# Delta-rule attention with routed experts: weight column written by ScalarE, gating split into choosing and weighing, new query places

## The chip, the cores and the metric

The kernel runs on one core of one Trainium2 chip. A core has five engines that run their own instruction lists and meet through semaphores: TensorE (PE in the profile; PEld is its weight load), VectorE (DVE), ScalarE (ACT), GpSimd (POOL) and SyncE (SP, which issues DMAs). The metric is the time of one execution on the device in microseconds; lower is better.

## The reference, cut to what matters

Eight sequences of 1024 tokens with 256 features are normalised; then two branches are computed from the same tokens. One is a gated delta-rule recurrence over 16 heads of 16 by 16 state, the other a layer of eight experts of which each token uses two. Their product is added to the input.

```python
def step(S, inp):                       # 128 (sequence, head) pairs, 1024 steps
    qt, kt, vt, at, bt = inp
    err = vt - jnp.einsum('bij,bi->bj', S, kt)
    S = at[:, None, None] * S + bt[:, None, None] * (kt[:, :, None] * err[:, None, :])
    return (S, jnp.einsum('bij,bi->bj', S, qt))

gates = softmax(xf @ gate_w)            # 8192 tokens, 8 experts
topw, topi = top_k(gates, 2)
topw = topw / sum(topw)
combine = sum(topw[:, :, None] * one_hot(topi, 8), axis=1)
h = gelu(_ln(xf @ w1[e] + b1[e]));  y[e] = h @ w2[e] + b2[e]
out = _ln(sum_e(combine[:, e] * y[e]) + xf)
x = x + s * silu(out)                   # s: the recurrence, normed, gated, @ Wo
```

## The kernel before

The 1024 steps are cut into eight blocks of 128 (`tau`), a block into 32 chunks of four steps. All 128 (sequence, head) pairs lie on the partitions, and the state is in PSUM. VectorE runs the recurrence: per block `prepare`, 32 times `chunk`, then `finish`. For each chunk `q_prod` (L1481) writes the state times the queries into a ring of four buffers, two chunks to a buffer; TensorE's `queries` (L643) sums such a buffer over one index into `q_ps`, and ScalarE's `takes` (L842) copies the sums to SBUF. There are 128 such query sums, 16 to a block, in one PSUM buffer: query k+1 waits for ScalarE's copy of query k, and the product that goes into the buffer of query k waits until TensorE has read it. `finish` needs the sixteenth copy of its block (L1527).

TensorE, ScalarE and GpSimd meanwhile go through four stages. Units: 20 for each of eight token blocks (projections, convolution, gates; L582 and L629), with the logits of the router at the head of each block. Scatter: VectorE, after block 1, makes the gating (which two experts, their weights) and the dispatch (a position for each token and choice); then GpSimd, for 64 groups of 128 tokens, copies the two weights of a token beside the two copies of its row (`rowpair`, L1103) and sends the rows to their places in DRAM with two indirect DMAs (L1106). The rows come from SP's loads (L440), in a ring of four. Experts: 39 tiles of 512 rows, worked in 78 halves; a half ends with two groups of matmuls closed by L731. Last stage: for 64 groups GpSimd gathers the two expert rows (L1129), scales and adds (L1135 to L1160), ScalarE makes the norm and SiLU, TensorE the output projection (L757).

The order on each engine is as written. Where TensorE and ScalarE stop for query sums is told by tables of numbers at the head of the file: `Q_UNITS` (after unit number n, up to query m), `Q_SCATTER` (queries during the scatter), `Q_HALVES` (after half n), `Q_LAST` and `Q_TILES` (in the last stage, for TensorE and for ScalarE). `G_STORE5`, `G_HEADS7` and `G_STORE6` say after which group SP stores or loads a block of the recurrence in the last stage.

In the gating, `shifted` is logits less their largest, `sel` marks the two chosen experts, `expd` is ScalarE's Exp of `shifted`, `comb` the normed weights. `gating(hf)` treats a quarter of the groups: L1251 to L1261 choose, L1263 to L1266 weigh. `dispatch` begins with a copy (L1272) that releases TensorE's prefix sums over `sel`, and L1276 waits for them.

## Time and profile before

| | before |
|---|---|
| median of 3 runs | 2852.01 us (2846.75 to 2855.87) |
| the profiled execution | 2870.31 us, its span 2868.6 us |
| VectorE busy | 2633.5 us (92% of the span) |
| TensorE busy | 2007.5 us (70%) |
| GpSimd busy | 1138.5 us (40%) |
| ScalarE busy | 1058.3 us (37%) |

The profile is one execution; its times are a little above the median of the others. A group of instructions is shown with its count, busy time and the mean of one in ns; what stands in brackets or behind a bar is the time that the engine was idle just before, and the instruction that ended that idle time. Shares of busy time are an average over the stages; what ends last in a stage is read from the waits and from the instructions in order of time.

### The profile page before, as it was taken

What the parts mean: (1) busy time and instruction counts of PE and PEld (TensorE: products, weight loads), DVE (VectorE), ACT (ScalarE), POOL (GpSimd) and SP (SyncE); (2) the same over time, 40 slices, a digit from 0 to 9 for tenths busy, and PEclk for the clock granted to TensorE, in tenths of its full rate; (3) what the DMA queues carried; (4) which work ended last, traced back from release to release, by engine and by line L of the source; (5) the groups of instructions that cost most, each with busy time, mean ns of one, the idle gap of its engine ahead of it and who ended that gap; (6) DMA issues with size and microseconds to landing.
All of it is one profiled execution on the core that took longest, in us unless ns stands there. A gap on an engine that the chain in (4) does not pass through costs nothing.

```text
span 2868.6 us, 35550 instructions
## 1 busy us (share of the span) xinstructions
PE 2007.5 (70%) x11430; PEld 1346.8 (47%) x11430; DVE 2633.5 (92%) x4255; ACT 1058.3 (37%) x2669; POOL 1138.5 (40%) x1260
## 2 busy tenths in 40 slices
PE   2979999999930447789998999889931445314442
PEld 1434665456610445457765677557730344304442
DVE  7188898999989999999989899899969999999995
ACT  4545344544110003455545545455422332222320
POOL 5141012200008871511133111321169887898742
PEclk9989999999965678899999999999975677656776
DMA  7458422322213663233322422233143544334311
GB/s 179 138 170 283 155 78 74 97 91 78 74 42 96 193 209 112 69 99 107 114 78 89 156 83 71 89 104 135 53 100 78 144 98 91 70 81 96 79 35 46
DMA packets 287202, 303.47 MB, mean 106 GB/s; under 512 B 31860, under 2 KB 264088, under 8 KB 282792
## 3 DMA queue, kind: packets, MB, share of 16 engines
q1 hardware_dynamic: 262440, 267.56, 30.2%
q0 software_dynamic: 24576, 33.64, 5.7%
q8 instruction: 91, 1.49, 0.2%
q14 instruction: 95, 0.78, 0.1%
HBM read 170.87 MB, written 130.24 MB: 105 GB/s over the span
## 4 chain that ended last, share of the span: by engine, by line
PE 52%; DVE 25%; POOL 11%; issue 5%; ACT 3%; DMA 3%; SPq 1%; ACTq 0%; POOLq 0%; DVEq 0%
PE q_ps L643 11%; PE y_ps L729 9%; PE t_ps L582 9%; PE h_ps L582 8%; PE h_ps L702 7%; POOL xs_scratch L1106 4%; DVE work L1461 4%; DVE d_ps L1452 3%; DVE work L1447 3%; DVE prod_q L1481 3%; ACT xT L886 2%; PE t_ps L712 2%; PE h_ps L704 2%; POOL svar L1115 2%; PE x_ps L686 1%
## 5 line engine op out<-in xcount | busy, mean ns | idle before, releaser
L643 PE MATMUL q_ps<-prod_q,ident 128*128 128x128 f32 x4096 | 584.5, 311 | 413.6 <-DVE prod_q L1481 402.1
L643 PEld LDWEIGHTS q_ps<-prod_q,ident 128*128 128x128 f32 x4096 | 566.5, 224 | 442.9 <-DVE prod_q L1481 418.6
L1115 POOL TENSOR_SCALAR svar<-ssq 128x1 f32<-128x1 f32 x156 | 88.7, 568 | 760.2 <-ACT xhl L895 758.5
L1461 DVE TENSOR_TENSOR work<-work 128x512 f32<-128x512 f32 x512 | 381.7, 745 | 0.5
L1481 DVE TENSOR_TENSOR prod_q<-d_ps,qg 128x1024 f32<-128x1024 f32 x256 | 311.3, 1216 | 46.7 <-PE q_ps L643 46.7
L1447 DVE TENSOR_TENSOR work<-d_ps,wu 128x512 f32<-128x512 f32 x512 | 350.8, 685 | 0.3
L1452 DVE TENSOR_REDUCE d_ps<-work 128x32 f32<-128x512 f32 x512 | 350.0, 684 | 0.3
L1466 DVE TENSOR_REDUCE delta<-work 128x128 f32<-128x512 f32 x512 | 345.3, 674 | 0.3
L729 PE MATMUL y_ps<-wp,passing 128*128 128x256 f32 x1248 | 309.2, 391 | 0.6 <-ACT passing L912 0.6
L842 ACT ACTIVATE work<-q_ps 128x128 f32<-128x128 f32 x128 | 35.5, 277 | 707.5 <-PE q_ps L643 677.5
L1129 POOL DMA_INDIRECT row_flat<-ys_scratch,posi x128 | 241.9, 1889 | 55.1 <-DMA row_flat<-xn_scratch 18.2
L582 PE MATMUL t_ps<-xT,wp 128*128 128x512 f16 x1152 | 263.1, 386 | 0.0
L582 PE MATMUL h_ps<-xT,wp 128*128 128x512 f16 x1152 | 261.2, 384 | 0.0
L702 PE MATMUL h_ps<-wp,xT 128*128 128x512 f16 x936 | 241.5, 396 | 13.1 <-ACT xT L886 12.9
L729 PEld LDWEIGHTS y_ps<-wp,passing 128*128 128x128 f32 x1248 | 224.2, 190 | 43.4 <-issue 9.6
L1471 DVE SCALAR_TENSOR_TENSOR d_ps<-d_ps,gq,delta 128x128 f32<-128x128 f32 x512 | 180.8, 353 | 0.3
L1032 POOL TENSOR_TENSOR stat<-stat,minus_half 128x1 f32<-128x1 f32 x64 | 52.4, 820 | 315.3 <-ACT stat L781 315.3
L582 PEld LDWEIGHTS t_ps<-xT,wp 128*128 128x128 f16 x1152 | 112.6, 99 | 134.0 <-issue 7.5
L582 PEld LDWEIGHTS h_ps<-xT,wp 128*128 128x128 f16 x1152 | 111.6, 98 | 131.3 <-issue 5.0
L1106 POOL DMA_INDIRECT xs_scratch<-row_flat,posi x128 | 148.0, 1156 | 37.5 <-issue 19.6
L757 PE MATMUL y_ps<-wo_sb,wp 128*128 128x256 f32 x128 | 46.8, 502 | 163.0 <-ACT xT L975 104.5
L912 ACT ACTIVATE passing<-t_ps,ecol_sb 128x256 f32<-128x256 f32 x312 | 150.6, 566 | 11.5 <-PE t_ps L712 11.2
(228 smaller groups left out, 3462.8 us busy)
## 6 DMA issues: line engine op xcount, KB each, us to landing
qkv_scratch<-passing SPq DMA_DIRECT2D x96, 256.0 KB, 2.5
kqv<-qkv_scratch SPq DMA_DIRECT2D x24, 1024.0 KB, 9.0
xs_scratch<-zeros SPq DMA_DIRECT2D x39, 514.0 KB, 4.3
xT<-xs_scratch SPq DMA_DIRECT2D x39, 514.0 KB, 5.0
wp<-w_scratch SPq DMA_DIRECT2D x39, 512.0 KB
wp<-in_w SPq DMA_DIRECT2D x39, 512.0 KB
ys_scratch<-row_flat SPq DMA_DIRECT2D x78, 256.0 KB, 2.5
row_flat<-xh_scratch SPq DMA_DIRECT2D x128, 128.0 KB, 2.7
```

Source lines behind the costliest of these rows:

```text
L582: last = nc.tensor.matmul(out_, a_, b_, start=(n == 0 and i == 0), stop=(n == of - 1 and i == 2))
L643: last = nc.tensor.matmul(q_ps[:, 0:QG * DH * CH].rearrange("p (k x) -> p k x", k=QG), ident[:, :], src[:, :, i, :], start=i == 0, stop=i ...
L702: nc.tensor.matmul(h_ps[:, c, :], xt_e[:, sl, j, h, r], w1_sb[:, sl, wh, j, :], start=j == 0 and i == 0, stop=False)
L729: nc.tensor.matmul(y_ps[:, c, :], act_sb[:, u % 2, m, c * P:(c + 1) * P], w2_sb[:, sl, m, :], start=m == 0, stop=False)
L1106: G.indirect_dma_start(xs_dram, bass.IndirectOffsetOnAxis(posi[:, a, g:g + 1], 0), rowpair[:, sl, a, :], None).then_inc(scat_s[sl], 16)
L1129: G.indirect_dma_start(f_in(g), None, ys_dram, bass.IndirectOffsetOnAxis(posi[:, a, g:g + 1], 0), compute_op=ALU.add).then_inc(ga_s[sl], 16)
L1447: at_w[h] = step(V.tensor_tensor(pw[h], bc_mid(st[h], CH), wu[:, n, :, 0:DH].rearrange("p (o c) i -> p o c i", o=1).broadcast_to(CJI), ALU ...
L1452: at_v[h] = step(V.tensor_reduce(vh[h], pw[h], AX, ALU.add))
L1461: at_o[h] = step(V.tensor_tensor(po[h], kg[:, n, :, :].rearrange("p (o i) c -> p o i c", o=1).broadcast_to(JIC), bc_mid(uj[:, n, h * HJ:(h ...
L1466: at_d[h] = step(V.tensor_reduce(dl[h], po[h], AX, ALU.add))
L1471: at_s[h] = step(V.scalar_tensor_tensor(out=st[h], in0=st[h], scalar=gq[:, n, CH - 1:CH], in1=dl[h], op0=ALU.mult, op1=ALU.add))
L1481: V.tensor_tensor(dst, last_of(state.rearrange("p j i -> p i j"), CH), qg[:, n, :, :].rearrange("p i (o c) -> p i o c", o=1).broadcast_to( ...
```

## The change

The copies of the weight column leave GpSimd: ScalarE writes both weights of a group with one instruction, as soon as the ring's buffer is free, and GpSimd's two indirect DMAs wait for that. ScalarE's query copies in the scatter get places of their own between these writes (`Q_ROWS`); before, they ran down freely there.

`gating` is cut in two. `choose` keeps the comparisons; three quarters may be chosen when six of the eight logits blocks are there, the fourth after the eighth. `weigh` then does Exp's share, sum, reciprocal and product once for all groups. The copy that releases the prefix sums stands between the two. ScalarE's Exp is one instruction over all groups, after the fourth `choose` has begun.

All query tables have new numbers (of `Q_TILES`, which follows `Q_LAST`, and of the rest of the tables nothing is shown). Before, the queries after half 77 end at 93 and `Q_LAST` begins with 96 after group 0; after the change 96 stands at half 74. SP's three places in the last stage go from 4, 11 and 36 to 1, 6 and 30. The core of the diff:

```diff
-Q_UNITS = {49: 1, 50: 2, 53: 3, 58: 4, 61: 5, 62: 6, 64: 7, 66: 8, 68: 9, 70: 10, 71: 11, 76: 12, 80: 13, 82: 14, 83: 15, 84: 16,
...
-Q_SCATTER = 44
-Q_HALVES = {0: 45, 1: 46, 2: 48, 14: 49, 15: 50, 16: 51, 17: 52, 18: 53, 19: 54, 20: 55, 21: 56, 22: 57, 23: 58, 24: 59, 25: 61, 26:
-     62, 27: 64, 40: 65, 41: 66, 42: 67, 43: 68, 44: 69, 45: 71, 46: 72, 47: 73, 48: 74, 49: 75, 50: 76, 51: 77, 52: 78, 53:
-     80, 65: 81, 66: 82, 67: 83, 68: 84, 69: 85, 70: 86, 71: 87, 72: 88, 73: 89, 74: 90, 75: 91, 76: 92, 77: 93}
-Q_LAST = {0: 96, 10: 97, 12: 98, 13: 99, 14: 100, 16: 101, 17: 102, 18: 103, 20: 104, 21: 105, 22: 106, 24: 107, 25: 108, 26: 109,
...
+Q_UNITS = {48: 1, 50: 2, 51: 3, 56: 4, 60: 5, 62: 6, 63: 7, 65: 8, 67: 9, 69: 10, 70: 11, 73: 12, 78: 13, 81: 14, 82: 15, 83: 16,
...
+Q_SCATTER = 40
+Q_ROWS = {29: 33, 34: 34, 39: 35, 44: 36, 49: 37, 54: 38, 59: 39}
+Q_HALVES = {1: 41, 2: 42, 3: 44, 4: 45, 5: 46, 6: 48, 17: 49, 18: 51, 19: 52, 20: 53, 21: 54, 22: 55, 23: 57, 24: 58, 25: 59, 26:
+     60, 27: 61, 28: 64, 39: 65, 40: 66, 41: 67, 42: 68, 43: 69, 44: 71, 45: 72, 46: 73, 47: 74, 48: 75, 49: 77, 50: 78, 51:
+     80, 62: 81, 63: 82, 64: 84, 65: 85, 66: 86, 67: 87, 68: 88, 69: 90, 70: 91, 71: 92, 72: 93, 73: 94, 74: 96}
+Q_LAST = {4: 97, 6: 98, 7: 99, 8: 100, 10: 101, 11: 102, 12: 103, 14: 104, 15: 105, 16: 106, 18: 107, 19: 108, 20: 109, 22: 110,
...
-            for hf in range(4):
-                act.wait_ge(s["gmax"], hf + 1)
-                r = slice(hf * HG, (hf + 1) * HG)
-                A(expd[:, r, :].rearrange("p b e -> p (b e)"), shifted[:, r, :].rearrange("p b e -> p (b e)"), ACT.Exp).then_inc(s["gexp"], 1)
+            act.wait_ge(s["gmax"], 4)
+            A(expd[:, :, :].rearrange("p b e -> p (b e)"), shifted[:, :, :].rearrange("p b e -> p (b e)"), ACT.Exp).then_inc(s["gexp"], 1)
+            act.wait_ge(s["pos_ready"], 1)
+            act.wait_ge(s["zero_out"], TILES * 16)
+            for g in range(NG):
+                sl = g % RING
+                if g >= RING:
+                    act.wait_ge(scat_s[sl], g // RING * 32)
+                A(rowpair[:, sl, :, D:D + 1].rearrange("p a o -> p (a o)"), wsel[:, :, g:g + 1].rearrange("p a o -> p (a o)"), ACT.Copy).then_inc(s["pair_w"], 1)
+                takes(Q_ROWS.get(g, 0))
...
                 pool.wait_ge(pair_in_s[sl], 32 * (g // RING + 1))
-                for a in range(2):
-                    G.tensor_copy(rowpair[:, sl, a, D:D + 1], wsel[:, a, g:g + 1]).then_inc(s["pair_w"], 1)
-                pool.wait_ge(s["pair_w"], 2 * g + 2)
+                pool.wait_ge(s["pair_w"], g + 1)
...
+            def weigh():
+                ex, cs = expd[:, :, :], csum[:, :]
+                dve.wait_ge(s["gexp"], 1)
+                go(V.tensor_tensor(ex, sel[:, :, :], ex, ALU.mult))
+                go(V.tensor_reduce(cs, ex, AX, ALU.add))
+                go(V.reciprocal(cs, cs))
+                go(V.tensor_tensor(comb[:, :, :], ex, last_of(cs, E), ALU.mult))
...
+                    dve.wait_ge(s["lg_free"], NB - 2)
+                    dve.wait_ge(s["tables_done"], 1)
+                    for hf in range(3):
+                        choose(hf)
                     dve.wait_ge(s["lg_free"], NB)
-                    dve.wait_ge(s["tables_done"], 1)
-                    for hf in range(4):
-                        gating(hf)
+                    choose(3)
+                    V.tensor_copy(delta[:, 0:1], delta[:, 0:1]).then_inc(s["sel_ready"], 1)
+                    dve.wait_ge(s["sel_ready"], 1)
+                    weigh()
                     dispatch()
```

Three places show what this does to the order. First ScalarE between the last unit (L824) and the first expert tile: Exp, then the twelve copies of query sums 33 to 44, then the first rows of the experts.

```order
L824 ACTIVATE passing<-t_ps 128x512 x2
L872 ACT_TABLE_LOAD
L872 ACTIVATE prod_q<-prod_q 128x128 x4
L842 ACTIVATE work<-q_ps 128x128 x12
L881 ACTIVATE w_slot<-xT 128x4
```

The same place after the change, down to the first copy of a query sum (L843) and the next weights.

```order
L825 ACTIVATE passing<-t_ps 128x512 x2
L871 ACT_TABLE_LOAD
L871 ACTIVATE prod_q<-prod_q 128x512
L880 ACTIVATE row_flat<-wsel 128x2 x30
L843 ACTIVATE work<-q_ps 128x128
L880 ACTIVATE row_flat<-wsel 128x2 x5
```

The four Exp have become one, and query copies now stand behind 30 and then each 5 of the new weight writes.

Second, VectorE at the end of the gating, from the last quarter's last choosing step to the wait for the prefix sums. In the names `prod_q` is the buffer that `expd`, `shifted` and the sums share.

```order
L1261 TENSOR_SCALAR sel<-sel 128x128
L1263 TENSOR_TENSOR prod_q<-sel,prod_q 128x128
L1264 TENSOR_REDUCE csum<-prod_q 128x16
L1265 RECIPROCAL csum<-csum 128x16
L1266 TENSOR_TENSOR comb<-prod_q,csum 128x128
L1272 COPY csum<-csum 128x1
L1273 MEMSET prod_q 128x512
L1274 MEMSET prod_q 128x8
L1276 COPY prod_q<-y_ps 128x512
```

The same place after the change:

```order
L1269 TENSOR_SCALAR sel<-sel 128x128
L1570 COPY delta<-delta 128x1
L1275 TENSOR_TENSOR prod_q<-sel,prod_q 128x512
L1276 TENSOR_REDUCE csum<-prod_q 128x64
L1277 RECIPROCAL csum<-csum 128x64
L1278 TENSOR_TENSOR comb<-prod_q,csum 128x512
L1284 MEMSET prod_q 128x512
L1285 MEMSET prod_q 128x8
L1287 COPY prod_q<-y_ps 128x512
```

The releasing copy (L1272, now L1570) has moved ahead of the weighing steps, which are there once, for all groups, and no longer in each quarter.

Third, TensorE at the end of the expert halves. Before, a query sum (one row is 16 matmuls; the trace counts 32 passes) follows the last half, and three more follow the first output projection (L757) of the last stage.

```order
L731 MATMUL y_ps<-brow,ones 128x256
L643 MATMUL q_ps<-prod_q,ident 128x128 x16
L757 MATMUL y_ps<-wo_sb,wp 128x256 x2
L643 MATMUL q_ps<-prod_q,ident 128x128 x48
L757 MATMUL h_ps<-wo_sb,wp 128x256 x2
```

After the change the last two sums of that block stand behind half 74, at the rows below, and halves 75 to 77 and five projections follow before the next one.

```order
L732 MATMUL y_ps<-brow,ones 128x256
L644 MATMUL q_ps<-prod_q,ident 128x128 x32
L687 MATMUL x_ps<-ident,xT 128x128 x8
L713 MATMUL t_ps<-ident,passing 128x128 x8
L703 MATMUL h_ps<-wp,xT 128x512 x6
L705 MATMUL h_ps<-brow,ones 128x512
```

Queries 94 to 96 have moved from the last stage into the halves.

## Rows read from the trace of the kernel before

**Rows 1.** Waits of VectorE: waiting line, releaser, us in total, times, longest.

```profile
DVE prod_q L1481 <- PE q_ps L643: 46.7, 4, 21.4
DVE work L1527 <- ACT work L842: 43.7, 5, 21.3
```

**Rows 2.** VectorE in order of time: start, us, instruction, idle before and releaser.

```profile
475.98 2.48 DVE L1527 TENSOR_TENSOR work<-work,wu 128x2048 f32<-128x2048 f32 x1 [6.29 <-ACT work L842]
...
1148.58 2.29 DVE L1527 TENSOR_TENSOR work<-work,wu 128x2048 f32<-128x2048 f32 x1 [0.40 <-ACT work L842]
...
1294.82 1.23 DVE L1481 TENSOR_TENSOR prod_q<-d_ps,qg 128x1024 f32<-128x1024 f32 x1 [9.49 <-PE q_ps L643]
...
1308.19 1.22 DVE L1481 TENSOR_TENSOR prod_q<-d_ps,qg 128x1024 f32<-128x1024 f32 x1
...
1472.27 2.29 DVE L1527 TENSOR_TENSOR work<-work,wu 128x2048 f32<-128x2048 f32 x1 [7.91 <-ACT work L842]
...
2129.68 2.29 DVE L1527 TENSOR_TENSOR work<-work,wu 128x2048 f32<-128x2048 f32 x1 [21.25 <-ACT work L842]
```

**Rows 3.** VectorE in order of time, in the gating and at the prefix sums.

```profile
810.23 0.29 DVE L1263 TENSOR_TENSOR prod_q<-sel,prod_q 128x128 f32<-128x128 f32 x1 [5.25 <-ACT prod_q L872]
...
818.15 0.29 DVE L1263 TENSOR_TENSOR prod_q<-sel,prod_q 128x128 f32<-128x128 f32 x1
...
819.41 0.29 DVE L1251 TENSOR_REDUCE lmax<-logits 128x16 f32<-128x128 f32 x1
...
839.36 0.69 DVE L1276 COPY prod_q<-y_ps 128x512 f32<-128x512 f32 x1 [3.26 <-PE y_ps L675]
```

**Rows 4.** TensorE in order of time, one unit ahead of the first query.

```profile
290.27 5.38 PE L582 MATMUL h_ps<-xT,wp 128*128 128x512 f16 x24
```

**Rows 5.** GpSimd's groups by line, 854 to 927 us: count, busy, mean ns, idle.

```profile
L1106 POOL DMA_INDIRECT xs_scratch<-row_flat,posi x26 | 41.7, 1605 | 7.6 <-issue 4.0 <-POOL row_flat L1103 3.6
L1103 POOL COPY row_flat<-wsel 128x1 f32<-128x1 f32 x26 | 23.2, 921 | 178.7 <-DVE posi L1306 178.6
```

**Rows 6.** GpSimd's groups by line again, 927 to 1086 us.

```profile
L1106 POOL DMA_INDIRECT xs_scratch<-row_flat,posi x103 | 107.2, 1041 | 30.2 <-issue 15.9 <-POOL row_flat L1103 13.7 <-DMA row_flat<-xh_scratch 0.6
L1103 POOL COPY row_flat<-wsel 128x1 f32<-128x1 f32 x102 | 15.9, 190 | 6.0 <-DMA row_flat<-xh_scratch 5.8
```

**Rows 7.** Line L1106: ns min/median/max, first and last start in us.

```profile
L1106 POOL DMA_INDIRECT xs_scratch<-row_flat,posi x128: 956/980/4949, 859.7 to 1084.6; - x128
```

**Rows 8.** VectorE in order of time: start of `prepare`, first q_prod, blocks 2 and 6.

```profile
854.79 4.42 DVE L1347 TENSOR_TENSOR wu<-kqv 128x4096 f32<-128x4096 f32 x1
...
924.75 1.22 DVE L1481 TENSOR_TENSOR prod_q<-d_ps,qg 128x1024 f32<-128x1024 f32 x1
...
2144.21 4.83 DVE L1347 TENSOR_TENSOR wu<-kqv 128x4096 f32<-128x4096 f32 x1
...
2235.21 1.21 DVE L1481 TENSOR_TENSOR prod_q<-d_ps,qg 128x1024 f32<-128x1024 f32 x1
```

**Rows 9.** In order of time: one indirect DMA of GpSimd, then VectorE beside it.

```profile
869.61 4.95 POOL L1106 DMA_INDIRECT xs_scratch<-row_flat,posi  x1 [0.30 <-issue]
...
869.33 4.41 DVE L1358 TENSOR_TENSOR kqv<-kqv,rinv 128x4096 f32<-128x4096 f32 x1
```

**Rows 10.** TensorE in order of time: the first query behind half 0.

```profile
1114.24 3.84 PE L643 MATMUL q_ps<-prod_q,ident 128*128 128x128 f32 x32
```

**Rows 11.** Line L731 by stretch (two a half): us, PE busy (count), PEld, PEclk, DMA.

```profile
1304.00:1434.00 130.00, 5.74 (x21) 1.81 (x20) 1.00 0.34 116
1472.00:1619.50 147.50, 7.22 (x26) 2.35 (x26) 0.94 0.29 94
```

**Rows 12.** TensorE in order of time: the end of half 77.

```profile
2086.05 0.28 PE L731 MATMUL y_ps<-brow,ones 2*128 2x256 f16 x1
```

**Rows 13.** Line L1135 (once a group) by stretch: us, GpSimd busy (count), PEclk, DMA.

```profile
2116.00:2236.00 120.00, 15.00 (x11) 0.57 0.28 61
2236.00:2321.00 85.00, 5.03 (x9) 0.70 0.54 137
```

More of the change, by code:

```diff
@@ L61 @@
-G_STORE5, G_HEADS7, G_STORE6 = 4, 11, 36
+Q_UNITS = {48: 1, 50: 2, 51: 3, 56: 4, 60: 5, 62: 6, 63: 7, 65: 8, 67: 9, 69: 10, 70: 11, 73: 12, 78: 13, 81: 14, 82: 15, 83: 16,
+     111: 17, 115: 18, 120: 19, 121: 20, 123: 21, 125: 22, 127: 23, 128: 24, 130: 25, 132: 26, 137: 27, 140: 28, 142: 29,
+     144: 30, 146: 32}
+Q_SCATTER = 40
[3 more added lines that the diff above has]
+     80, 62: 81, 63: 82, 64: 84, 65: 85, 66: 86, 67: 87, 68: 88, 69: 90, 70: 91, 71: 92, 72: 93, 73: 94, 74: 96}
@@ new lines @@
+Q_LAST = {4: 97, 6: 98, 7: 99, 8: 100, 10: 101, 11: 102, 12: 103, 14: 104, 15: 105, 16: 106, 18: 107, 19: 108, 20: 109, 22: 110,
+     23: 111, 24: 112, 35: 113, 36: 114, 38: 115, 39: 116, 40: 117, 42: 118, 43: 119, 44: 120, 46: 121, 47: 122, 48: 123, 50:
+     124, 51: 125, 52: 126, 54: 127, 55: 128}
+Q_TILES = {7: 97, 9: 98, 10: 99, 11: 100, 13: 101, 14: 102, 15: 103, 17: 104, 18: 105, 19: 106, 21: 107, 22: 108, 23: 109, 25: 110,
+     26: 111, 27: 112, 38: 113, 39: 114, 41: 115, 42: 116, 43: 117, 45: 118, 46: 119, 47: 120, 49: 121, 50: 122, 51: 123, 53:
+     124, 54: 125, 55: 126, 57: 127, 58: 128}
@@ L62 @@
+G_STORE5, G_HEADS7, G_STORE6 = 1, 6, 30
 KEPT = NG - B
@@ L1245, in last_of, with choose @@
                     ap.rearrange("p (a o) -> p a o", o=1).broadcast_to(shape)
-            def gating(hf):
+            def choose(hf):
                 r = slice(hf * HG, (hf + 1) * HG)
                 full = [P, HG, E, E]
-                sh, sl_, ex, cs = shifted[:, r, :], sel[:, r, :], expd[:, r, :], csum[:, r]
+                sh, sl_ = shifted[:, r, :], sel[:, r, :]
                 go(V.tensor_reduce(lmax[:, r], logits[:, r, :], AX, ALU.max))
```

11 lines of the change are left out of this document (removed).

## The prediction

> **What bounds the kernel now.** I read the waits of VectorE first. VectorE runs all eight blocks of the recurrence one after another, and once the start-up is over it idles only where the groups name a releaser. The totals are 46.7 us before q_prod (L1481) and 43.7 us before L1527 in `finish` [rows 1]; single stalls are listed in [rows 2], and two lie in the gating [rows 3]. So the end is set by VectorE's work plus those stalls, and a tail behind block 7. An edit helps if it shortens VectorE's own rows or ends such a stall, or harms if it makes one. A stall means that TensorE came late to a query product: q_prod writes a ring of four, so the first product of query k+4 waits for query k.
>
> The sum below is made against the profiled span, 2868.6 us (2870.3 us with what lies around it). The median of the other runs is 2852.0, 0.6% less; I carry the difference in us over to it.
>
> **Part 1: queries in the unit stage (Q_UNITS).** TensorE has no idle time there, so a query one unit earlier is one unit (5.38 us) earlier [rows 4]. The first query stands one unit earlier, but the second does not, so the 21.4 us stall [rows 1] shrinks by only some 4.4 us. The sixteenth is one unit earlier too, and it ends the 6.29 us stall [rows 2]: VectorE leaves block 0 some 5.4 us earlier. The thirty-second moves two units; VectorE did not wait there, so nothing comes of that. Term: **-5.4**.
>
> **Part 2: choosing and weighing.** Choosing three quarters when six of eight logits are there gives nothing by itself: VectorE gets there near 798 us, and nothing in the gating waits for logits [rows 3]. What counts is the order. Before, the first quarter waits 5.25 us for ScalarE's Exp [rows 3]; after, Exp is needed only when all four have been chosen, some 20 us later, and costs nothing. Before, each quarter's four weighing steps stand ahead of the copy that releases TensorE's prefix sums: from 818.15 to the next quarter's 819.41, 1.26 us, four times 5.0 us. After, they are one set of 512 columns (three rows like L1276's 0.69 us, one small, about 2.4 us), and run while TensorE makes the prefix sums, in the 3.26 us that VectorE waited before [rows 3]. Term: -5.25 - 5.0 = **-10.2**. Positions are ready at 854.9 - 5.4 - 10.2 = 839.3.
>
> **Part 3: the scatter.** GpSimd loses 128 copies of the weight column. In the first 73 us, beside `prepare`, 26 copies took 23.2 us and 26 DMA issues 41.7 us; later copies are 190 ns each and issues 1041 ns, in 159 us for 51 groups with one wait of 5.8 us: 3.0 us a group [rows 5, 6]. After the change a step there is two issues of 0.98 us [rows 7] and two gaps of 0.3 us, some 2.55 us, and with the same surplus as now (3.0 less 0.3 for the copies) 2.7 us. ScalarE writes both weights of a group in one instruction while the rows are loading; it is nearly idle here. What is queued behind that write on ScalarE are the seven query copies of Q_ROWS, and TensorE and VectorE wait for those. The copy after group 29 is due when VectorE needs query 34, near 962; group 29 comes near 935, so I cost it nothing.
>
> How many steps fit beside `prepare` (69.9 us [rows 8]) the trace does not show. With the issues as slow as now, 3.8 us a step, 18 steps: the scatter ends at 909 + 46 x 2.7 = 1033. If slowness goes by instruction, two instead of four a step give 26: then it would end at 909 + 38 x 2.7 = 1012; the copy after group 59 waits for query 39, near 1004 (query 33 near 924, 13.4 us each [rows 2]), and four groups later it is 1014. If nothing is gained beside `prepare` (12.5 steps), 909 + 51.5 x 2.7 + 5.8 = 1054. I take 1027, between the first two; before, the last issue ended near 1085.6 [rows 7].
>
> The issue of 4.95 us stands beside L1358 of 4.41 us, and both end together [rows 9]: GpSimd's issue waited for a VectorE tensor_tensor that reads two SBUF tiles. The Trainium skill, "SBUF — State Buffer", section "Who interferes with whom", says that such a tensor_tensor holds up only GpSimd's reads and infers that descriptor generation is spared. By that all 41.7 us of issues would fall to about 1 us each and the scatter would end at the query-bound 1014. The row speaks against it, so the sum goes by the slower steps.
>
> **Part 4: the expert halves (Q_HALVES).** From the last issue to the end of half 0 are 28.6 us (1085.6 to 1114.2 [rows 7, 10]). With a query, a half takes 13.0 us (10 halves in 130); a second query adds 3.8 us; without queries 13 halves took 147.5, or 11.35 us each, part of it beside `prepare` [rows 11]. Now query 48 follows half 6, so it is copied 28.6 + 11.4 + 5 x 13.0 + 2 x 3.8 + 4 = 117 us after the scatter's end S. VectorE arrives at L1527 of block 2 at 1148.2 - 15.6 = 1132.6. With S = 1027 it waits 11.6 us where before it waited 0.4 [rows 2]. Term: **+11.6** (0 at S = 1014, 39 at 1054).
>
> Then follow 11 halves without a query (7 to 17), about 125 us, and query 49; VectorE's product that needs it comes 136.7 us after L1527 (1294.8 less its 9.49 of waiting, less 1148.6 and the 0.4 alike), so query 49 at about +129 is in time. In blocks 3 to 5 it goes the same way, because 11 and not 12 or 13 halves stand between the blocks' queries: the last query of a block, 11 halves and four extra queries after the first (143 + 15 = 158 us), is copied before VectorE reaches L1527, which is 169.6 us behind the product that waits for the first (1294.8 to 1472.3 less 7.9 [rows 2]). So the stalls of the expert stage all go: 46.7 - 21.4 = 25.3 of L1481, 43.7 - 6.3 = 37.4 of L1527, together **-62.7**. The largest is block 5's 21.25 us [rows 2], where queries 94 to 96 stood behind the first output product of the last stage; query 96 now follows half 74.
>
> What is late next: halves 75 to 77 end about 26 us after L1527 of block 5; before, half 77 ended 22 us before VectorE got there (2086.3 [rows 12] against 2129.7 - 21.3). The last stage starts near 2089, much as before, but VectorE is some 47 us further on.
>
> **Part 5: the last stage.** Its tensor work on GpSimd slows VectorE: `prepare` took 91.0 us there against 69.9 beside the scatter [rows 8]. Starting later against VectorE, it overlaps about half of block 6's `prepare`: -11.5, and a little less of its chunks: -2.5. In block 7 its groups now last as long as the queries, which I put at +5. Term: **-9** (from -15 to +5). GpSimd needs 9.4 us a group where it isn't slowed, 10.9 where it is (11 in 120 us, 9 in 85 [rows 13]); the table asks for 20 groups per 15 queries of 13.4 us, 10 us each, so queries still set the pace. SP's stores and loads after groups 1, 6 and 30 wait for ends of `finish` and `prepare` that now come earlier against these groups, with eight groups of rows loaded ahead behind them: nothing. After the last query come groups 59 to 63, about 28 us if those without products take half of 9.4, and SP stores the last block only after their SiLU. `finish` hides most of it: 14.5 us from L1527 to its end (2129.7 to 2144.2 [rows 2, 8]) and some 8 us ahead of L1527. Term: **+6** (0 to 12).
>
> **Sum.** -5.4 - 10.2 + 11.6 - 62.7 - 9 + 6 = -69.7 us: span 2799, and 2852.0 - 69.7 = **2782** for the median.
>
> **Rivals.**
> (a) The issues aren't held up by VectorE once the copies are gone: 2.55 us a group throughout, the queries bound the scatter at S = 1014, 11.6 us less, 2771. The 4.95 us issue speaks against it. Chance 0.10. (It is the rule of the Trainium skill in part 3.)
> (b) The waits of the copies pass to the issues: S between 1054 and 1069 (3.0 us steps kept), VectorE waits 39 to 54 us at L1527 of block 2. 2809 to 2824. For it: issues and copies were held by the same VectorE rows. 0.13.
> (c) TensorE comes late all the same: granted clock 1.00 in the expert chunks but 0.94 over the quiet stretch [rows 11]; if it now waits more and the clock falls, a query costs more and half of the 62.7 comes back: 2813 (0.10), all of it: 2845, no change that can be told (0.05).
> (d) Slower: the last stage becomes GpSimd's. It starts at the same time as before, but VectorE comes 70 us earlier and needs group 58 at 2741: 620 us for 57 groups, 10.9 us each. If VectorE's denser work holds GpSimd to 12.5 us a group throughout, group 58 comes at 2833, the span ends near 2890 and the median near 2873. It decides from 12.25 us on. Against it: 9.4 us in the chunks [rows 13]. 0.07.
>
> **Chances and range.** The forecast 2782 has 0.55, its own range 2762 to 2806. With (a), (b) and the first half of (c) the range 2760 to 2828 holds about 0.88 by these cases; I keep it, since the terms of the last stage are bounded by neighbours only. What differs by less than 0.3% (8.6 us) can't be told from no change here. Faster by more: 0.55 + 0.10 + 0.13 + 0.10 = 0.88; within: 0.05; slower: 0.07.
>
> **What would show it.** In the trace after: no Exp wait in the gating, and positions near 839; the scatter ending near 1027 at some 2.7 us a group; one stall of 5 to 20 us at L1527 of block 2; none at the first queries of blocks 3 to 5 nor at L1527 of block 5; experts ending within 10 us of 2089; `prepare` of block 6 near 80 us. Stalls of 8 us and more in blocks 3 to 5 would make part 4 wrong; GpSimd without idle time through the last stage, part 5.

## The result and the profile after

The changed kernel took 2801.06 us (median of 4 runs, 2799.50 to 2807.18), the kernel before 2853.00 (4 runs, 2846.75 to 2855.87): a ratio of 0.9825, 95% interval 0.9802 to 0.9847, so 1.8% faster. Forecast were 2782, in a range of 2760 to 2828. The profiled execution has a span of 2805.4 us, 63.2 less than the 2868.6 of before; the medians lie 51.9 us apart, because the profiled execution of before stood 17 us above its median and that of after 6 us. In a later series (e5) the two were 57.5 us apart (2801.38 against 2858.90). The accounts below are made between the two spans.

The same line numbers don't hold: q_prod is now L1492, the wait in `finish` L1538, `prepare` starts with L1358, the query sums are L644 and their copies L843, the closing matmuls of a half L732, the indirect DMAs of the scatter L1113.

VectorE's waits after, by waiting line and releaser (us in total, times, longest); they answer to [rows 1]:

```profile
DVE prod_q L1492 <- PE q_ps L644: 38.4, 3, 23.0
...
DVE work L1538 <- ACT work L843: 15.4, 2, 10.6
```

The totals fell from 90.4 to 53.8 us, but one line has a new longest wait. VectorE in order of time (start, us, instruction, idle before) shows where it is; this answers to [rows 2]:

```profile
1090.14 1.22 DVE L1492 TENSOR_TENSOR prod_q<-d_ps,qg 128x1024 f32<-128x1024 f32 x1 [23.00 <-PE q_ps L644]
...
1163.42 2.29 DVE L1538 TENSOR_TENSOR work<-work,wu 128x2048 f32<-128x2048 f32 x1 [10.60 <-ACT work L843]
...
1469.71 2.29 DVE L1538 TENSOR_TENSOR work<-work,wu 128x2048 f32<-128x2048 f32 x1
...
1776.02 2.29 DVE L1538 TENSOR_TENSOR work<-work,wu 128x2048 f32<-128x2048 f32 x1
...
2082.43 2.29 DVE L1538 TENSOR_TENSOR work<-work,wu 128x2048 f32<-128x2048 f32 x1
```

The three rows without a bracket end blocks 3, 4 and 5: the 7.91 and 21.25 us that stood there are gone. Block 2, which lost 0.40 us, now loses 33.6. VectorE's path between the same places of the two traces (starts of `prepare`, which [rows 8] has for blocks 2 and 6) gives the account:

| stretch | before, us | after, us | difference | forecast |
|---|---|---|---|---|
| up to `prepare` of block 0 | 151.6 | 149.8 | -1.8 | none |
| block 0 | 338.2 | 331.6 | -6.6 | -5.4 |
| block 1 and the gating | 365.0 | 355.5 | -9.5 | -10.2 |
| block 2 | 307.0 | 339.7 | +32.7 | +11.6 |
| blocks 3 to 5 | 982.4 | 919.0 | -63.4 | -62.7 |
| block 6 to the end | 724.4 | 709.8 | -14.6 | -3 |
| sum | 2868.6 | 2805.4 | -63.2 | -69.7 |

Two terms are off: block 2 by 21 us and the last stage by 12, in opposite directions, so that the sum is off by 6.5 only. The gating without a wait for Exp, in order of time on VectorE, answers to [rows 3]:

```profile
817.36 0.15 DVE L1570 COPY delta<-delta 128x1 f32<-128x1 f32 x1
817.55 0.69 DVE L1275 TENSOR_TENSOR prod_q<-sel,prod_q 128x512 f32<-128x512 f32 x1
...
821.45 0.69 DVE L1287 COPY prod_q<-y_ps 128x512 f32<-128x512 f32 x1 [0.38 <-PE y_ps L676]
```

The weighing (L1275 on) stands between the copy that releases TensorE and the row that needs TensorE's sums, and the wait there is 0.38 us instead of 3.26. `prepare` of block 2 began at 836.9 (839.3 forecast).

GpSimd in the scatter, by line, first beside `prepare` (837 to 907 us), then to the end (907 to 1047): count, busy, mean ns, idle. They answer to [rows 5, 6]:

```profile
L1113 POOL DMA_INDIRECT xs_scratch<-row_flat,posi x33 | 59.9, 1816 | 172.6 <-ACT row_flat L880 163.2 <-issue 8.5 <-DMA row_flat<-xh_scratch 0.9
...
L1113 POOL DMA_INDIRECT xs_scratch<-row_flat,posi x96 | 98.3, 1024 | 40.9 <-issue 33.8 <-DMA row_flat<-xh_scratch 6.7 <-ACT row_flat L880 0.3
```

And two rows of GpSimd in that scatter: the line's summary (ns min/median/max, first and last start), which answers to [rows 7], and the one long gap:

```profile
L1113 POOL DMA_INDIRECT xs_scratch<-row_flat,posi x128: 954/960/5962, 838.1 to 1044.4; - x128
...
1027.70 0.96 POOL L1113 DMA_INDIRECT xs_scratch<-row_flat,posi  x1 [7.93 <-issue]
```

Without copies beside them the issues still take 1.8 us in the mean beside `prepare` (one of them 5.96), so only 16 groups fit there. The last issue ends at 1045.8, not 1027.

TensorE in order of time: the end of half 0, the sum of query 41 behind half 1, the end of half 77 (the latter two answer to [rows 10, 12]):

```profile
1074.40 0.28 PE L732 MATMUL y_ps<-brow,ones 2*128 2x256 f16 x1
...
1086.19 3.84 PE L644 MATMUL q_ps<-prod_q,ident 128*128 128x128 f32 x32
...
2096.96 0.28 PE L732 MATMUL y_ps<-brow,ones 2*128 2x256 f16 x1
```

Half 0 ends 28.9 us after the last issue (28.8 before), and 39.6 us sooner than before. Query 41 ends at 1090.0, and VectorE's product for query 45, which writes the same buffer, starts at 1090.14: that is the stall of 23.0 us. Half 77 ends at 2097, 8 us later than forecast, and 14.8 us behind L1538 of block 5, where before it came 43 us ahead of that place.

### The profile page after: what moved, and what is told of

The parts are those of the page before. It is cut to its first block, busy times and chain, and to the rows that moved or that the text cites. A ratio compares the mean times of both kernels' runs of the same rounds, so it can differ in the third digit from the quotient of the medians.

```text
span 2805.4 us, 35474 instructions
## 1 busy us (share of the span) xinstructions
PE 1991.2 (71%) x11430; PEld 1330.0 (47%) x11430; DVE 2612.6 (93%) x4243; ACT 1068.2 (38%) x2730; POOL 1113.9 (40%) x1132
## 4 chain that ended last, share of the span: by engine, by line
DVE 64%; PE 16%; issue 8%; DMA 7%; POOL 3%; ACT 1%; SPq 1%; POOLq 0%; ACTq 0%; DVEq 0%
DVE work L1472 9%; DVE d_ps L1463 9%; DVE work L1458 8%; DVE prod_q L1492 8%; PE t_ps L583 5%; PE h_ps L583 4%; DMA xs_scratch<-row_flat,posi 3%; PE q_ps L644 3%; DVE d_ps L1482 3%; DVE work L1467 2%; DMA row_flat<-xh_scratch 2%; DVE wu L1427 2%; DVE work L1423 2%; DVE work L1398 1%; DVE work L1335 1%
## 5 line engine op out<-in xcount | busy, mean ns | idle before, releaser
L644 PE MATMUL q_ps<-prod_q,ident 128*128 128x128 f32 x4096 | 570.0, 306 | 412.7 <-DVE prod_q L1492 323.5
L644 PEld LDWEIGHTS q_ps<-prod_q,ident 128*128 128x128 f32 x4096 | 551.8, 220 | 442.4 <-DVE prod_q L1492 338.8
L1472 DVE TENSOR_TENSOR work<-work 128x512 f32<-128x512 f32 x512 | 368.5, 720 | 0.6
L1458 DVE TENSOR_TENSOR work<-d_ps,wu 128x512 f32<-128x512 f32 x512 | 351.5, 687 | 0.3
L1492 DVE TENSOR_TENSOR prod_q<-d_ps,qg 128x1024 f32<-128x1024 f32 x256 | 311.8, 1218 | 38.4 <-PE q_ps L644 38.4
L1113 POOL DMA_INDIRECT xs_scratch<-row_flat,posi x128 | 157.3, 1229 | 213.2 <-ACT row_flat L880 163.5
L843 ACT ACTIVATE work<-q_ps 128x128 f32<-128x128 f32 x128 | 35.3, 276 | 464.1 <-PE q_ps L644 452.3
L1041 POOL TENSOR_TENSOR stat<-stat,minus_half 128x1 f32<-128x1 f32 x64 | 59.7, 935 | 305.5 <-ACT stat L782 305.5
```

The costliest lines, as they stand in the source:

```text
L644: last = nc.tensor.matmul(q_ps[:, 0:QG * DH * CH].rearrange("p (k x) -> p k x", k=QG), ident[:, :], src[:, :, i, :], start=i == 0, stop=i ...
L1113: G.indirect_dma_start(xs_dram, bass.IndirectOffsetOnAxis(posi[:, a, g:g + 1], 0), rowpair[:, sl, a, :], None).then_inc(scat_s[sl], 16)
L1458: at_w[h] = step(V.tensor_tensor(pw[h], bc_mid(st[h], CH), wu[:, n, :, 0:DH].rearrange("p (o c) i -> p o c i", o=1).broadcast_to(CJI), ALU ...
L1472: at_o[h] = step(V.tensor_tensor(po[h], kg[:, n, :, :].rearrange("p (o i) c -> p o i c", o=1).broadcast_to(JIC), bc_mid(uj[:, n, h * HJ:(h ...
L1492: V.tensor_tensor(dst, last_of(state.rearrange("p j i -> p i j"), CH), qg[:, n, :, :].rearrange("p i (o c) -> p i o c", o=1).broadcast_to( ...
```

## The experiments

The theory that the runs test, T: the end of the scatter, S, sets TensorE's start into the experts; from there the tables decide which queries are late. So the earlier scatter and the tables have to act together, block 2 loses what S is late for queries 41 to 48, and blocks 3 to 5 lose nothing. The rivals are named with each run. Below, a ratio is always to the kernel before in the same series on the same chip, with its 95% interval.

### The tables undone (e1)

```diff
-Q_SCATTER = 40
+Q_SCATTER = 44
-Q_HALVES = {1: 41, 2: 42, 3: 44, 4: 45, 5: 46, 6: 48, 17: 49, 18: 51,
+Q_HALVES = {0: 45, 1: 46, 2: 48, 14: 49, 15: 50, 16: 51, 17: 52,
...
-G_STORE5, G_HEADS7, G_STORE6 = 1, 6, 30
+G_STORE5, G_HEADS7, G_STORE6 = 4, 11, 36
```

> The changed kernel with the tables Q_UNITS, Q_SCATTER, Q_HALVES, Q_LAST, Q_TILES and the three G_ places of the kernel before; the new gating and ScalarE's weights stay. Theory T (the earlier scatter only moves TensorE's work forward; the new tables are what ends the stalls of blocks 3 to 5): query 44 is asked for before half 0 again, arrives near 1062, so half 0 ends near 1087 (1114.3 before, 1074.7 after), block 2 loses nothing, and blocks 3 to 5 lose 50 to 60 of their 62.7 us again; block 6 starts near 2117 and the span is about 2840 (2830 to 2850). Rival R1 (the earlier scatter alone gives the gain, the tables hardly matter): within 5 us of the changed kernel, 2800 to 2810. Rival R2 (the tables alone carry it): the span of before, 2860 to 2870.

Measured: 2831.06 us, ratio 0.9892 (0.9854 to 0.9930), span 2830.3. VectorE's stalls from block 2 on, in order of time:

```profile
1437.69 2.29 DVE L1538 TENSOR_TENSOR work<-work,wu 128x2048 f32<-128x2048 f32 x1 [2.40 <-ACT work L843]
...
1588.52 1.22 DVE L1492 TENSOR_TENSOR prod_q<-d_ps,qg 128x1024 f32<-128x1024 f32 x1 [14.13 <-PE q_ps L644]
...
1765.96 2.29 DVE L1538 TENSOR_TENSOR work<-work,wu 128x2048 f32<-128x2048 f32 x1 [7.84 <-ACT work L843]
...
2094.23 2.29 DVE L1538 TENSOR_TENSOR work<-work,wu 128x2048 f32<-128x2048 f32 x1 [21.75 <-ACT work L843]
```

With the old tables block 2 loses nothing, as query 44 is asked for ahead of half 0 (which then ends at 1086.7), and blocks 3 to 5 lose 46.1 us. Both rivals fall: the earlier scatter doesn't give the gain without the tables, and 33 us of it (2831.06 against 2864.07) stay without them. T had put the stalls at 50 to 60 and the span 10 us too high; its pattern holds. It also bears on the new Q_UNITS: block 0 takes 332.9 us here with the old places, 338.2 in the profile of before, and 326.4 to 332.0 in ten runs with the new ones. The table gives something, but what one run shows of it, as the -6.6 of the account, is no closer than 6 us.

### GpSimd writes the weights again (e2)

```diff
-                pool.wait_ge(s["pair_w"], g + 1)
+                for a in range(2):
+                    G.tensor_copy(rowpair[:, sl, a, D:D + 1], wsel[:, a, g:g + 1]).then_inc(s["pair_w"], 1)
+                pool.wait_ge(s["pair_w"], 2 * g + 2)
```

> The changed kernel with GpSimd writing the two weight columns of a step again (two copies each, 128 in all) and ScalarE's loop left out; tables and gating as in the changed kernel. Theory T (the end of the scatter sets half 0, query 41 and so the two stalls of block 2, and all that follows): the scatter ends near 1064 instead of 1045.8, half 0 near 1093 instead of 1074.7, the two stalls of block 2 sum to about 52 instead of 33.6, and every later start moves by 18: span 2824 (2815 to 2830). Rival R1 (the steps are bounded by the DMA issues and the rows' arrival, the copies were hidden): scatter end within 5 us of 1046, span 2805 to 2810.

Measured: 2833.32 us, ratio 0.9904 (0.9875 to 0.9933), span 2830.0. The line's summary on GpSimd, and VectorE's two stalls of block 2:

```profile
L1107 POOL DMA_INDIRECT xs_scratch<-row_flat,posi x128: 959/983/4950, 839.4 to 1067.2; - x128
...
1113.41 1.23 DVE L1486 TENSOR_TENSOR prod_q<-d_ps,qg 128x1024 f32<-128x1024 f32 x1 [48.00 <-PE q_ps L644]
...
1186.69 2.29 DVE L1532 TENSOR_TENSOR work<-work,wu 128x2048 f32<-128x2048 f32 x1 [10.60 <-ACT work L843]
```

S is 1068.1, the stalls of block 2 sum to 58.6 us, 25 more than after, and the start of block 3 and the end of the span move by 23 and 25 us: the scatter's copies were not hidden. T had S at 1064, the stalls at 52 and the span at 2824, up to 2830. With the old copies the new tables and gating keep 31 us of the gain (2833.32 against 2864.07 for the kernel before in that series).

The run shows one thing more. Its scatter ends 233.7 us after VectorE starts `prepare` of block 2; in the kernel before that was 230.8. Against VectorE the scatter is as late as before, and still blocks 3 to 5 lose nothing. So the new tables end those stalls by themselves, but then nearly all of it is paid in block 2: 58.6 us, where before blocks 2 to 5 lost 62.8 in all. With these places only the earlier scatter turns that into a gain.

### The heads of block 3 loaded later (e3)

```diff
-                if g == NG - 8:
-                    load_heads(3)
...
+            load_heads(3)
             for k in range(TILES):
```

> The changed kernel with the load of block 3's heads moved from step 56 of the scatter to behind the first two experts' loads on SP's queue. Theory T (that load holds step 57 by 7.9 us, and the end of the scatter passes to query 41 and to the end): scatter end near 1038, stalls of block 2 near 26 instead of 33.6, span 2797 (2794 to 2801). Rival R1 (the rows of the last steps come no sooner, or the load now delays the experts' first weights): within 3 us of the changed kernel.

Measured: 2798.29 us, ratio 0.9783 (0.9744 to 0.9821), span 2793.5. GpSimd's summary of the line, and VectorE's first stall of block 2:

```profile
L1112 POOL DMA_INDIRECT xs_scratch<-row_flat,posi x128: 954/960/4947, 835.7 to 1030.8; - x128
...
1073.68 1.23 DVE L1491 TENSOR_TENSOR prod_q<-d_ps,qg 128x1024 f32<-128x1024 f32 x1 [9.02 <-PE q_ps L643]
```

T had S near 1038 and the stalls near 26 us; they are 1032.1 and 19.6. The gap of 7.4 to 8.7 us ahead of group 57, which stands in the six traces with ScalarE's weights and the load in its old place (after, e1, e5, e6, e7, e9), is in none of the five with the load moved (e3, e4, e8, e10, e11), so the load on SP's queue made it. The scatter takes 196.4 to 200.9 us in these five and 200.9 to 211.4 in the six. By time alone the move can't be told from nothing: 2798.29 here against 2801.38 for the changed kernel in e5, a later series, and the ratios overlap.

### New places for block 2 and what follows (e4, and e11 on another chip)

```diff
-Q_SCATTER = 40
-Q_ROWS = {29: 33, 34: 34, 39: 35, 44: 36, 49: 37, 54: 38, 59: 39}
-Q_HALVES = {1: 41, 2: 42, 3: 44, 4: 45, 5: 46, 6: 48, 17: 49, 18: 51,
+Q_SCATTER = 42
+Q_ROWS = {29: 33, 34: 34, 39: 35, 44: 36, 49: 37, 54: 38, 58: 39, 62: 40}
+Q_HALVES = {0: 44, 1: 46, 2: 48, 13: 49, 14: 51, 15: 52, 16: 53, 17: 54,
```

> The heads' load moved as in e3, and new tables for blocks 2 to 5: queries 41 and 42 asked for ahead of half 0 (Q_SCATTER 42, two more places in Q_ROWS), 44, 46 and 48 after halves 0, 1 and 2, and block 3's queries four halves sooner, those of blocks 4 and 5 three; the last stage's tables unchanged. Theory T (VectorE is the bound once no query is late, and the 33.6 us of block 2 are lost to the places of queries 41 to 48 alone): no stall at the products nor at the finish of block 2, block 3 starts near 1143, block 6 near 2062, span 2772 (2766 to 2780), unless the last stage is the bound. Rival R1 (the halves have no room for it: experts end near 2110, 45 us behind VectorE's block 6, and the last stage, by GpSimd, sets the end): VectorE's block 6 near 2062, but stalls at the queries of the last stage, span 2785 to 2800. Rival R2 (queries of blocks 3 to 5 become late): stalls over 5 us there and a span near 2800.

> The kernel of e4 itself, on the chip of e9 and e10. Every theory: span 2770 to 2775, VectorE without a stall over 0.5 us from block 1 on, 48 to 55 us of excess in blocks 6 and 7.

Measured: 2771.92 us, ratio 0.9685 (0.9648 to 0.9723), span 2772.9; the second time, e11, 2773.45, ratio 0.9702 (0.9679 to 0.9726), span 2772.4. The two stalls of block 0 are in e11 as well, 15.5 us. VectorE's waits on queries in e4, by line:

```profile
DVE prod_q L1489 <- PE q_ps L641: 13.4, 2, 12.8
...
DVE work L1535 <- ACT work L840: 4.8, 1, 4.8
```

All of these 18.2 us of e4 lie in block 0. From block 1 to the end VectorE waits for no query, block 3 starts at 1140.5, block 6 at 2059.1, and the span is the one that T gave. Experts end at 2102.9, 44 us behind block 6, as the first rival said, but the last stage catches up without a stall. Against e3, which has the load moved and the old places, the new places take 19.6 us of stall and 20.6 us of span (2793.5 to 2772.9): with S about where e3 has it, all that block 2 still lost was a matter of places. The last stage is no bound at this pace.

### The changed kernel again, and with the old gating (e5, e6)

In e6 the gating of before replaces `choose` and `weigh`, with ScalarE's four Exp and the release in `dispatch`.

> The changed kernel itself, on the chip of e6 to e8, so that these can be set against it. Every theory: a span near 2805 (2796 to 2810), the same two stalls of block 2 (23.0 and 10.6 us, within 1), half 0 within 3 us of 1074.7.

> The changed kernel with the gating of the kernel before: four quarters, each of which waits for ScalarE's Exp and weighs its own tokens, and the signal to TensorE's prefix sums behind the last. Theory T (gating stands on VectorE's path and sets the scatter's start, so its cost passes on whole): finish of block 1 to prepare of block 2 59 us again longer by 10 (69.7 in before, 59.4 in after), scatter start and end 10 later, stalls of block 2 as in the changed kernel, since queries and scatter move together; span 10 above e5 (8 to 12). Rival R1 (block 2 waits for TensorE anyway and swallows it): stall of block 2 smaller by 10 and the span of e5.

Measured: e5 2801.38 us, ratio 0.9785 (0.9762 to 0.9808), span 2803.2, stalls of block 2 16.7 and 10.6 us, so the first is 6 us less than in the first profile, which "within 1" did not allow, and half 0 ends at 1069.5, 5 us sooner and not within 3. e6 2819.56 us, ratio 0.9861 (0.9836 to 0.9885), span 2816.3. VectorE's two waits in the gating of e6:

```profile
801.25 0.29 DVE L1272 TENSOR_TENSOR prod_q<-sel,prod_q 128x128 f32<-128x128 f32 x1 [9.11 <-ACT prod_q L873]
...
830.39 0.69 DVE L1285 COPY prod_q<-y_ps 128x512 f32<-128x512 f32 x1 [3.26 <-PE y_ps L676]
```

From L1536 of block 1 to `prepare` of block 2 e6 needs 73.5 us and e5 59.4: 14 us, more than T's 10, and the span is 13.1 us above e5, where T had 8 to 12. ScalarE's first Exp stands behind its units of the first stage, the last of which ends only at 799.5; VectorE came 6 us sooner than in e5 and waited 9.11 us. It passes on whole: the stalls of block 2 are not smaller (35.7 against 27.3), and the rival falls.

Seven traces have the changed kernel's places from block 2 on, and they give T's main law seven times. With `prepare` of block 2 at B and the scatter's end at S, the two stalls of block 2 together are S - B less a constant, to within 4 us:

| run | S - B, us | stalls of block 2, us | difference |
|---|---|---|---|
| after | 208.9 | 33.6 | 175.2 |
| e2 | 233.7 | 58.6 | 175.1 |
| e3 | 197.6 | 19.6 | 178.0 |
| e5 | 205.6 | 27.3 | 178.2 |
| e6 | 210.1 | 35.7 | 174.3 |
| e7 | 202.1 | 23.9 | 178.2 |
| e9 | 204.6 | 27.1 | 177.6 |

The prediction's rule (query 48 copied 117 us after S, VectorE there at 1132.6, 293.3 us after B) is the same law with 176.3. The constant comes in two groups, and so does the time from S to the end of half 0: 28.4 to 28.9 us in after, e2 and e6, 25.9 to 26.5 in the other four. Why isn't known.

### What slows VectorE in the last two blocks (e7, e9, e10)

`prepare` and the chunks of blocks 6 and 7 take longer than those of block 4 (70.0 and 208.4 us): 72 us in all before, 49 after. Means of VectorE's groups over one block of chunks tell which instructions these are: first block 5 of the changed kernel, then its block 6 (count, busy, mean ns, idle):

```profile
L1472 DVE TENSOR_TENSOR work<-work 128x512 f32<-128x512 f32 x63 | 43.0, 682 | 0.0
...
L1458 DVE TENSOR_TENSOR work<-d_ps,wu 128x512 f32<-128x512 f32 x62 | 42.6, 687 | 0.0
...
L1472 DVE TENSOR_TENSOR work<-work 128x512 f32<-128x512 f32 x62 | 53.8, 867 | 0.0
L1458 DVE TENSOR_TENSOR work<-d_ps,wu 128x512 f32<-128x512 f32 x62 | 42.5, 686 | 0.0
```

Only L1472 grows, the one instruction of a chunk that reads two SBUF tiles; L1458 of the same size reads one of its inputs from PSUM and doesn't, and none of the others does. In block 6 of the kernel before the same instruction took 1014 ns:

```profile
L1461 DVE TENSOR_TENSOR work<-work 128x512 f32<-128x512 f32 x62 | 62.8, 1014 | 0.0
```

The Trainium skill, "SBUF — State Buffer", section "Who interferes with whom", says that a VectorE instruction with two SBUF inputs contends with a GpSimd instruction that reads SBUF, and that one with at most one SBUF input doesn't, outside the modes that use both ports; the 867 against 686 ns agree. Which of GpSimd's operations cost it was open. In e7 GpSimd's scale and shift, the last layer norm's gain and bias, are cut to one column (the shift alike):

```diff
-                G.tensor_tensor(f_in(g), f_in(g), rows_sb[:, 0, :], ALU.mult).then_inc(s["fmul"], 1)
+                G.tensor_tensor(f_in(g)[:, 0:1], f_in(g)[:, 0:1], rows_sb[:, 0, 0:1], ALU.mult).then_inc(s["fmul"], 1)
```

> The changed kernel with GpSimd's two products of the last layer norm's gain and bias (128 by 256 each, for each of 64 groups) cut to one column, so the output lacks gain and bias on the other columns. It weighs what GpSimd's work beside VectorE costs in blocks 6 and 7, where prepare takes 80.1 and 91.6 us (70.0 elsewhere) and the chunks 219.9 and 214.5 (208.4 elsewhere), 49 us in all. Theory T (GpSimd's operations with two inputs slow VectorE's, each by its own time; these are half of them): the excess falls to 20 to 30 us, span 2775 to 2788. Rival R1 (the excess is from the gathers, the DMAs or TensorE, not from these): excess 45 to 50, span within 4 us of e5. Rival R2 (all of it is from these two): excess under 8 us, span near 2758.

Measured: 2787.67 us, ratio 0.9743 (0.9722 to 0.9763), span 2786.3. The excess of blocks 6 and 7 did not fall: 55 us (5.0 and 12.9 in the two `prepare`, 20.1 and 17.2 in the chunks). From `prepare` of block 6 to the end it is 7.2 us shorter than e5, and that lies in `finish` (19.4 and 17.8 us in e5, 15.9 and 14.0 here); the other 9.7 us come from ahead of it, most of them from block 0 and the scatter. No forecast holds: T had 20 to 30 us, the first rival 45 to 50 and the span of e5, the second under 8. Two rows that start together, of GpSimd and of VectorE, show what took the place:

```profile
2246.76 2.95 POOL L1155 TENSOR_TENSOR wp<-wp 128x1024 f32<-128x1024 f32 x1
...
2246.81 3.52 DVE L1472 TENSOR_TENSOR work<-work 128x512 f32<-128x512 f32 x1
```

GpSimd's gate product started 50 ns sooner; VectorE's row ends 0.62 us after it, nearly its whole own time: it waited until GpSimd was through. There are 16 such products in the last stage. Set each row of VectorE in blocks 6 and 7, `finish` included, against the same row of block 4. The rows that stand beside one of the 16 lose 18 us in the profile of after, 22 in e5, 26 in e4, 29 in before and 38 in e7 (the text ahead of e9 has 12 to 36, a lower count). All other rows lose 43 us in after and in e5 and 20 in e7. So without the scale and shift the other rows did lose about half, as T said; most of it came back beside the gate products. Which of the 16 meet a row of VectorE with two SBUF inputs differs from run to run, and the loss with it.

The GpSimd operation need not have started sooner itself. The longest such row of the chunks in the profile of after:

```profile
2241.78 1.57 POOL L1136 DMA_INDIRECT row_flat<-ys_scratch,posi  x1
2242.79 2.94 POOL L1155 TENSOR_TENSOR wp<-wp 128x1024 f32<-128x1024 f32 x1
...
2242.37 4.00 DVE L1472 TENSOR_TENSOR work<-work 128x512 f32<-128x512 f32 x1
```

VectorE's row came 0.42 us ahead of the product, behind an issue of GpSimd that was under way, and ended 0.64 us after the product. In e9 and e10 each product is cut into four:

```diff
-                G.tensor_tensor(og[:, tau % 2, :, r], og[:, tau % 2, :, r],
-                                oT_v[:, :, half * HB:(half + 1) * HB, :].rearrange("p g b t -> p g (b t)"), ALU.mult)
+                for g in range(KC):
+                    for part in range(2):
+                        b0 = half * HB + part * (HB // 2)
+                        r = slice(b0 * P, (b0 + HB // 2) * P)
+                        G.tensor_tensor(og[:, tau % 2, g, r], og[:, tau % 2, g, r],
+                                        oT_v[:, g, b0:b0 + HB // 2, :].rearrange("p b t -> p (b t)"), ALU.mult)
```

> The changed kernel with each of GpSimd's 16 gate products of the last stage (128 by 1024, 2.95 us) cut into four of 128 by 256; nothing else. In the last two blocks VectorE's products of two SBUF tiles run longer whenever one of GpSimd's operations lies beside them, and most of all beside this one (up to 4.0 us instead of 0.68; over the runs so far 12 to 36 us of the 49 to 72 us that the two blocks are longer lie beside these 16). Theory T (VectorE's product waits for the whole rest of GpSimd's operation, so the loss grows with the length of one operation and hangs on chance hits): no VectorE product of the chunks over 2.2 us any more, the excess of blocks 6 and 7 36 to 44 us instead of 49 to 52, span 2788 to 2800 (e5: 2803). Rival R1 (the loss goes by GpSimd's total time, however cut): excess 48 to 55, span 2800 to 2808.

> The kernel of e4 with the same cut. In e4 five of these products fell on VectorE's products in block 6 and two or three on those of block 7, 26 us in all. Theory T: about a quarter of it stays, excess 30 to 38 us instead of 52, span 15 to 20 under e11: 2752 to 2758. Rival R1: the span of e11 within 4 us.

Measured: e9 2804.06 us, ratio 0.9804 (0.9779 to 0.9829), span 2802.2, excess 49.5 us. e10 2766.32 us, ratio 0.9681 (0.9658 to 0.9703), span 2764.5, excess 42 us, 7.9 us of span under e11. e9 is as its rival said, e10 lies between; T's quarter is not seen in either (what stands beside the pieces loses 20.3 and 14.9 us, and 20.8 beside the whole products in e11). Two rows of e10 show one reason, six pieces of GpSimd in one row and VectorE's row that came while they ran:

```profile
2128.74 4.69 POOL L1156 TENSOR_TENSOR wp<-wp 128x256 f32<-128x256 f32 x6
...
2130.94 3.05 DVE L1473 TENSOR_TENSOR work<-work 128x512 f32<-128x512 f32 x1
```

The pieces stand one behind the other, and VectorE's row ends at 2133.99, 0.56 us after the last of them: it did not get in between the four that still ran or followed. T's "no product of the chunks over 2.2 us" fails by one row of 2.63 us in e9 and by this one and one of 2.49 in e10. Whether pieces with other work between them would help wasn't tried. e10 is the fastest kernel of the study; its lead over e11 is within what the intervals allow.

### Queries of the first stage three units sooner (e8)

```diff
-Q_UNITS = {48: 1, 50: 2, 51: 3, 56: 4, 60: 5, 62: 6, 63: 7, 65: 8,
+Q_UNITS = {45: 1, 47: 2, 48: 3, 53: 4, 57: 5, 59: 6, 60: 7, 62: 8,
```

> The kernel of e4 with every place of Q_UNITS three units sooner (queries 1 to 32 in the first stage). Theory T (the stalls of block 0 near 290 and 465, 18 us together, come from the places of queries 1 and 16, which trail their products by 54 and 16 us, and the last unit leaves 13.5 us of room before TensorE's prefix sums): both stalls under 3 us, a stall of up to 5 us in the gating, block 2 starting 13 to 17 us sooner, span 13 us under e4's: 2756 to 2762. Rival R1 (TensorE's units, that now come behind the queries, are late for block 1 or for the gating): a stall of over 10 us there and the span of e4, 2770 to 2774.

Measured: 2779.47 us (2765.47 to 2786.75), ratio 0.9706 (0.9667 to 0.9745), span 2779.9. VectorE's stalls after block 0:

```profile
593.62 1.22 DVE L1487 TENSOR_TENSOR prod_q<-d_ps,qg 128x1024 f32<-128x1024 f32 x1 [8.37 <-PE q_ps L639]
...
824.02 0.69 DVE L1270 TENSOR_TENSOR prod_q<-sel,prod_q 128x512 f32<-128x512 f32 x1 [12.59 <-ACT prod_q L866]
```

Block 0 lost its stalls and ended 20 us sooner, but block 1 lost 15.9 us at queries 17 and 18 and the gating 12.6 at Exp, which stands behind the last unit on ScalarE. The rival is right, and the span is 6 us above the range it gave: queries taken sooner make the units later. Exp begins at 823.3 here and at 808.9 in e4, and what block 0 gains is lost to it and to block 1's first queries.

## Why the prediction was right or wrong

**What bounds the kernel**: right. VectorE's stalls and their places made the result, to within 1 us for blocks 3 to 5 (-63.4 against -62.7), e1 shows that the earlier scatter does not end them without the tables, and e2 that the tables do end them with a scatter as late as before, but then pay 58.6 us in block 2.

**Part 1**, -5.4: the account has -6.6, and with the spread that e1 shows the term is neither confirmed nor refuted closer than 6 us. The second stall of block 0 is steadier: 6.3 us in both traces with the old places, 4.8 in all ten with the new. **Part 2**, -10.2: the gating's own stretch (L1527 of block 1 to `prepare`) went from 69.6 to 59.4 us, -10.2, and the new gating is the reason, as e6 shows. The two waits that the term named are gone or nearly so in the rows above, but e6 undoes order and weighing together, so what each gives by itself no run shows.

**Part 3** is the step that failed: it mis-sized the end of the scatter. S was put at 1027, between 1033 and 1014; it is 1045.8. Two things were missing. First, "18 steps" beside `prepare` was taken as the slower of two likely values and 26 steps as the other; it was 16 after, and 15.5 to 17.5 in all eleven traces without the copies. Eight issues take 2.4 to 6.0 us there after instead of 0.96, so taking the copies away in part only moved the waiting onto the issues. Rival (b) said this, with S from 1054 on, and lies nearer to the trace than rival (a), which falls. The longest issue stands beside four rows of VectorE that read two SBUF tiles each:

```profile
861.80 5.96 POOL L1113 DMA_INDIRECT xs_scratch<-row_flat,posi  x1 [0.30 <-issue]
...
861.56 6.39 DVE L1398 TENSOR_TENSOR work<-kqv 128x2048 f32<-128x2048 f32 x4
```

It ends at 867.76, 0.8 us behind the third of the four (866.99), not much less than an issue's own 0.96. In [rows 9], too, the issue does not end together with the row, as I read it, but 0.8 us behind it. S = 1014, which the inference on descriptor generation in the Trainium skill, "SBUF — State Buffer", section "Who interferes with whom", would have given, did not come; whether an issue waits with its reading of the positions in SBUF or with making descriptors, no run tells.

Second, the hold-up of 5.8 us in [rows 6] was kept only in the bound of 1054 and left out of 1033; it is there after as well, 7.9 us, and e3 shows that SP's load of block 3's heads makes it. The step of 2.7 us was right: the 48 groups from 906.7 to 1045.8 take 2.73 each when the 7.9 are left out.

**Part 4**: the mechanism and its numbers hold. Query 48 was copied at 1163.0, 117.3 us after S; the rule had 117. Put with the true S, it gives 1162.8 - 1132.6 = 30 us instead of 11.6, and 33.6 were measured. I placed the wait at L1527 of block 2 alone; most of it (23.0 us) comes sooner, at the product for query 45, which needs query 41 behind half 1. That moves the place, not the sum, since the later queries then have that much less to wait.

**Part 5**: -3 forecast, -14.6 measured. The tail was +9.2 (`finish` of block 7 from 13.2 to 17.8 us, from its end to the span's end 29.9 to 34.5), for +6. The contention in `prepare` and the chunks was -22.7 for -9, outside its bounds of -15 to +5; the remaining -1.1 lies around `finish` of block 6. Its largest part came as forecast: `prepare` of block 6 overlaps less and took 80.1 us (-10.9, -11.5 forecast). How long it takes goes with how long the experts have been over when it starts:

| run | end of half 77 | `prepare` of block 6 starts | it takes, us |
|---|---|---|---|
| before | 2086.3 | 2144.2 | 91.0 |
| e1 | 2050.4 | 2108.8 | 90.4 |
| after | 2097.2 | 2095.6 | 80.1 |
| e4 | 2102.9 | 2059.1 | 69.9 |

The miss is in the chunks and in block 7, put at -2.5 and +5: the chunks' excess went from 30.8 to 17.6 us, and `prepare` of block 7 changed by 1.4. I had priced contention there by time; by the rows of e7 it comes in single collisions of up to 4 us, and in e5 the same kernel has 22.2 us in the chunks. Bounds of -25 to +5 would have been in place.

**The rivals**: (c) and (d) did not come. No query of blocks 3 to 5 was late, and GpSimd in the last stage still idled between groups.

**The number**: 2782 against 2801. 6.5 of the 19 us are the sum, 11.3 that the profiled execution of before stood so far above its median while the sum was carried over in us, 1 the median of before itself. The range held it. That the sum came so close is partly luck: block 2 lost 21 us more than forecast, and the last stage gained 12 us more.
